# A two-layer graph network: nine more row-fetched tiles per layer, an earlier sum of statistics, and surplus gathers that keep their row numbers in the first layer

### What does this kernel compute?

```python
h = relu(layernorm(x)); h = batchnorm(h, g0, b0)
for W1, b1, g, bt, W2, b2 in two layers:
    agg = segment_sum(h[src], dst, 12500)      # 212500 rows of 256 floats gathered and summed
    h = relu(batchnorm((h + agg) @ W1 + b1, g, bt))   # statistics over all nodes
    h = relu(h @ W2 + b2)
out = x + relu(h)
```

### What was edited?

Row-fetched tiles come in four of eleven groups, and from group 6 on; groups 24 to 31, which had none, have them too. That makes 69 such groups of 197 per layer in place of 60: 6, 9, 14, 17, 20, 22, 25, 28, 31, 33, ... 190, 193, 196. The byte offsets of the first 24 groups' rows get a plane of their own. The early statistics cover 92 blocks in place of 94 and are aggregated behind group 193 of the loop in place of behind group 195. The last group of the walk has no filler matmuls. The surplus gathers keep their real row numbers in layer 0 and are marked as beyond the table only at the start of layer 1's walk, once layer 0's have landed.

```diff
-SP_EVERY = 3
-SP_GROUPS = [g for g in range(3 * SP_EVERY, NGR, SP_EVERY) if not PLAIN <= g < 32]
+SP_TILES, SP_IN = 4, 11
+SP_GROUPS = [6, 9] + [g for g in range(14, NGR) if g * SP_TILES % SP_IN < SP_TILES]
...
-BN_EARLY = NB - 4
+BN_EARLY = NB - 6
...
-        sp_src = edge_ints[:, NG * G:NG * G + NC_G * P].rearrange("p (c e) -> p c e", e=P)
+        sp_src = edge_ints[:, NG * G:NG * G + (NC_G + 1) * P].rearrange("p (c e) -> p c e", e=P)
...
-                        sp_src[g % P:g % P + 1, g // P, at_lane:at_lane + SP_AT], engines=(mybir.EngineType.SP,),
+                        sp_src[g % P:g % P + 1, NC_G if g < PLAIN else g // P, at_lane:at_lane + SP_AT], engines=(mybir.EngineType.SP,),
...
-            setup(pool.tensor_scalar(sp_src, src_rows[:, :, (G - 1) * P:G * P], float(ROW_BYTES), None, ALU.mult))
+            setup(pool.tensor_scalar(sp_src[:, 0:NC_G, :], src_rows[:, :, (G - 1) * P:G * P], float(ROW_BYTES), None, ALU.mult))
+            setup(pool.tensor_scalar(sp_src[:, NC_G, :], src_rows[:, 0, (G - 1) * P:G * P], float(ROW_BYTES), None, ALU.mult))
...
-                    if layer == 0 and g == NGR:
+                    if layer == 1 and g == NGR:
                         pool.wait_ge(rest_marked, 1)
...
-                        limits = dict(bounds_check=NPAD - 1, oob_is_err=False) if g >= NGR else {}
+
+                        limits = dict(bounds_check=NPAD - 1, oob_is_err=False) if layer == 1 and g >= NGR else {}
...
-                              fill=not (layer == 0 and g in SET_TAKEN)).then_inc(groups_done, 1)
+                              fill=g < NGR - 1 and not (layer == 0 and g in SET_TAKEN)).then_inc(groups_done, 1)
...
                 dve.wait_ge(src_ready, 1)
+                for slot in range(R - 2, R):
+                    for j in range(G):
+                        dve.wait_ge(tile_landed[slot][j], last_landed(0, slot, j))
                 dve.tensor_scalar(rest, rest, beyond[:, 0:1], None, ALU.add).then_inc(rest_marked, 1)
...
-                    sum_early()
+                        if g == NGR - 4:
+                            sum_early()
...
             begin_walk(0)
-            mark_rest()
             walk(0)
             dense(0)
             begin_walk(1)
+            mark_rest()
             walk(1)
```

More of the change, by code:

```diff
@@ L80 @@
 SELF_FIRST = 16
-PERIOD = math.lcm(SP_EVERY * SP_BUFS, R)
+PERIOD = SP_IN * R
 ALIKE = 32
@@ L107 @@
 assert E - N + FIRST_NODE + NODE_TOL <= NGR * GE and STEP + 2 * REACH < 2 ** SHIFTS
-assert BLOCKS_REACHED[SP_GROUPS[2]] <= SELF_FIRST and BLOCK_END[BN_EARLY - 1] + 4 < NGR and len(BLOCKS_AFTER[NGR - 1]) == 2 and max(len(x) for x in BLOCKS_AFTER[:NGR - 1]) == 1
+assert BLOCKS_REACHED[SP_GROUPS[2]] <= SELF_FIRST and BLOCK_END[BN_EARLY - 1] + 4 <= NGR - 4 and len(BLOCKS_AFTER[NGR - 1]) == 2 and max(len(x) for x in BLOCKS_AFTER[:NGR - 1]) == 1
 assert max(PREP_AT[0]) < PLAIN - R and max(PREP_AT[1]) < P - R
@@ L326, in build @@
         POOL_SETUP = 7
-        POOL_ROWS = POOL_SETUP + 1
+        POOL_ROWS = POOL_SETUP + 2
         SETUP_CHECKED = 19
@@ L819, in fetch_rows @@
                     _, found = nc.values_load_multi_w_load_instructions(
-                        sp_src[g % P:g % P + 1, g // P, at_lane:at_lane + SP_AT], engines=(mybir.EngineType.Activation,),
+                        sp_src[g % P:g % P + 1, NC_G if g < PLAIN else g // P, at_lane:at_lane + SP_AT], engines=(mybir.EngineType.Activation,),
                         min_val=0, max_val=(N - 1) * ROW_BYTES, skip_runtime_bounds_check_because="every source is a node")
@@ L1106, in prep @@
                     dve.wait_ge(pool_setup, POOL_ROWS)
-                    for at_lane, end in ((32, 64), (64, P)) if c == 0 else ((0, P),):
-                        step(dve.tensor_scalar(sp_src[at_lane:end, c, :], tmp[at_lane:end, (G - 1) * P:G * P], float(ROW_BYTES), None,
-                                               ALU.mult))
+                    step(dve.tensor_scalar(sp_src[:, c, :], tmp[:, (G - 1) * P:G * P], float(ROW_BYTES), None, ALU.mult))
                 elif stage == SHIFTS + 2:
@@ L1253, in walk @@
                         dve.sem_inc(src_plain, NC_G)
-                        dve.wait_ge(windows_loaded, 16 * sum(WINDOW_DMAS))
                     with dve.Fori(0, NG) as g:
@@ L1270, in walk @@
                     dve.wait_ge(pairs_added, (layer + 1) * NALL + 2)
+                    if layer == 0:
+                        dve.wait_ge(windows_loaded, 16 * sum(WINDOW_DMAS))
                     for b in range(NB):
```

### What did one profiled run look like?

How to read it: one execution, slowest core, us unless ns; L and a number is a source line. 1 busy time by engine, 2 the same in 40 slices (tenths; PEclk the granted TensorE clock), 3 DMA queues, 4 the chain that set the end, 5 groups by cost and what they waited for, 6 DMA issues and landing times.

```text
span 4147.5 us, 72565 instructions
## 1 busy us (share of the span) xinstructions
PE 3488.9 (84%) x15086; PEld 2564.4 (62%) x15086; DVE 1471.1 (35%) x3331; ACT 300.7 (7%) x708; POOL 3086.0 (74%) x3227
## 2 busy tenths in 40 slices
PE   2878888798898898898888888888888888888878
PEld 1656656566666666666666656666666665666656
DVE  8852354322222222223552222222222222222237
ACT  5300000000000000000343000000000000000007
POOL 3777777777777777777777777777777777777776
PEclk9989999899999999999999999999999999999999
DMA  9333333444444434444243433334343343344337
GB/s 308 100 108 111 109 102 105 110 111 111 111 111 111 111 110 111 111 110 111 86 135 109 110 107 111 111 111 111 111 111 110 111 111 110 110 111 111 111 104 230
DMA packets 253783, 487.35 MB, mean 118 GB/s; under 512 B 76269, under 2 KB 155497, under 8 KB 253331
## 3 DMA queue, kind: packets, MB, share of 16 engines
q0 software_dynamic: 153696, 397.70, 34.3%
q1 hardware_dynamic: 83708, 77.02, 6.2%
q10 hardware_dynamic: 15927, 7.90, 1.0%
HBM read 466.05 MB, written 38.49 MB: 122 GB/s over the span
## 4 chain that ended last, share of the span: by engine, by line
POOL 68%; issue 22%; PE 4%; DVE 3%; DMA 2%; ACT 1%; SPq 0%; DVEq 0%; POOLq 0%
POOL rows L521 68%; PE mm_ps L743 3%; DMA rows<-in_x 1%; PE agg_ps L609 1%; ACT acc L780 1%; DVE ln_stats L885 0%; DVE work L1292 0%; DVE acc L1298 0%; DMA rows<-node_rows,edge_ints 0%; DMA node_rows<-acc 0%; PE mm_ps L654 0%; PE set_ps L612 0%; DMA acc<-in_x 0%; PE mm_ps L575 0%; PE tr_ps L575 0%
## 5 line engine op out<-in xcount | busy, mean ns | idle before, releaser
L521 POOL DMA_INDIRECT rows<-node_rows,edge_ints x3202 | 3065.3, 957 | 988.1 <-issue 974.6
L609 PE MATMUL agg_ps<-rows,onehot 128*128 128x257 f32 (+1 forms) x6064 | 1976.0, 411 | 520.2 <-DMA rows<-node_rows,edge_ints 504.1
L609 PEld LDWEIGHTS agg_ps<-rows,onehot 128*128 128x128 f32 x6064 | 1021.3, 191 | 1162.1 <-DMA rows<-node_rows,edge_ints 1017.7
L612 PE MATMUL set_ps<-bias_b,ident 128*128 128x256 f32 x5166 | 1542.9, 380 | 0.0
L1167 DVE SCALAR_TENSOR_TENSOR acc<-agg_ps,in_first,acc 128x257 f32 (+1 forms) x394 | 191.0, 485 | 2593.5 <-PE agg_ps L609 2579.2
L612 PEld LDWEIGHTS set_ps<-bias_b,ident 128*128 128x128 f32 x5166 | 986.0, 191 | 137.8
L1050 DVE TENSOR_TENSOR onehot<-dst_all,lane_ps 128x1024 f32<-128x1024 f32 x394 | 476.7, 1210 | 1.5 <-issue 1.5
L793 ACT ACTIVATE bn_root<-bn_var 128x2 f32<-128x2 f32 x3 | 0.6, 203 | 3702.8 <-DVE bn_var L1026 3702.8
L654 PE MATMUL mm_ps<-work,w_a 128*128 128x128 f32 x1568 | 237.1, 285 | 14.1 <-DVE work L1177 10.6
L654 PEld LDWEIGHTS mm_ps<-work,w_a 128*128 128x128 f32 x1568 | 214.9, 193 | 40.0 <-DVE work L1177 13.6
L743 PE MATMUL mm_ps<-w_b,work 128*128 128x256 f32 x784 | 181.0, 393 | 27.6 <-ACT work L853 17.0
(11 more groups left out here) (162 smaller groups left out, 783.6 us busy)
## 6 DMA issues: line engine op xcount, KB each, us to landing
work<-node_rows SPq DMA_DIRECT2D x7680, 1.0 KB
work<-node_rows ACTq DMA_DIRECT2D x7680, 1.0 KB
rows<-node_rows,edge_ints POOLq DMA_INDIRECT x3202
node_rows<-acc SPq DMA_DIRECT2D x27, 896.0 KB, 8.3
acc<-in_x SPq DMA_DIRECT2D x13, 896.0 KB, 11.7
rows<-in_x SPq DMA_DIRECT2D x13, 896.0 KB, 7.3
out<-acc SPq DMA_DIRECT2D x13, 896.0 KB
acc<-in_x SPq DMA_DIRECT2D x1, 768.0 KB
```

The source lines that it names most:

```text
L521: pool.indirect_dma_start(tile_of(slot, j, D), None, tables[layer][:, :], bass.IndirectOffsetOnAxis(src_all[:, g * G + j:g * G + j + 1], 0 ...
L609: mm = pe.matmul(to, lanes_of[:, t, :], at_tile, start=(t == 0), stop=(t == FILLED[g] - 1))
L612: pe.matmul(set_ps[:, 0:D], ident[:, :], bias_b[layer][:, :], start=True, stop=True)
```

### What were the times without the change?

| | |
|---|---|
| time, median of 3 runs | 4153.98 us (4151.67 to 4154.21) |
| profiled execution, its own time | 4149.25 us |
| its span | 4147.5 us |
| PE busy | 3488.9 us (84%) |
| DVE busy | 1471.1 us (35%) |
| POOL busy | 3086.0 us (74%) |
| chain that ended last | POOL 68%, issue 22%, PE 4%, DVE 3%, DMA 2% |
| DMA traffic | 487.35 MB, mean 118 GB/s |
| POOL's waits for the table stores | 11.6 us in two, the longer 6.2 us |

### What happened to the run time?

New time over old: 1.0203, so slower.

The changed kernel took 4233.91 us (median, 4229.04 to 4241.52) against 4151.15 us (4147.46 to 4154.21) for the kernel before in the same runs: a ratio of 1.0203, 95% interval 1.0192 to 1.0214. That is 83 us slower, where 38 us faster had been forecast.

The account below looks back on a forecast made before the run. The prediction took the kernel to be bound by GpSimd issuing gathers back to back. From 4154 us it took 22.7 for gathers and 16 for walk ends, added 1 for contention: 4116 us, 4101 to 4136 eight times in ten.

Parts of the forecast that it names:

- The step that failed: SyncE and ScalarE queues: a row tile costs about 25.7 us and fits into 26.5 us, 0.8 us to spare.
- The gain from gathers: GpSimd: 9 gathers fewer per layer, 18 in all, at 1.26 us each, saving 22.7 us.
- The ends of the walks: End of each layer's walk: PE finishes 7 to 9 us earlier after the last gather; 8 taken, 16 in all.
- the early aggregates: End of each walk: two aggregates, 5.3 us with neighbours, delay the last sum; moved earlier, they fall into VectorE's idle time.
- the filler matmuls: Between the last group's last tiles: they add some 2.5 us at a slow clock and are dropped.
- the forecast had 1 us: Table stores of layer 0: surplus gathers now moving real rows cost 1 us by contention, given back.
- strongest rival: Row queues take over 28 us per tile, PE then GpSimd wait: about 4175 us; slower by over 0.2% 0.05.

### Why was the prediction wrong?

**The main cause.** The change fetches the eighth tile of 69 groups per layer, not 60, row by row with 64 small DMAs on each of two queues, SyncE's and ScalarE's. That asks for such a row tile every 26.5 us of gathers, and the two queues together bring one only every 27.9 us in the first walk, 27.5 in the second, once they issue without pauses. From then on the row tiles set the length of both walks: TensorE waited 423.0 us for them and GpSimd 113.6 us for TensorE. With the old 60 tiles and everything else as changed, the kernel took 4147.2 us against 4151.0 for the kernel before; with the new pattern alone, 4248.1 us.

**The step that failed.** The forecast took the cost of a row tile as its period less the queue's wait, 29.0 - 3.3 = 25.7 us, and found that it fits into 26.5 us "with only 0.8 us to spare". The 25.7 us were read correctly (bursts of 25.4 and 25.8 us), but they are the time of a burst (a queue's two offset loads and 64 issues for one tile) behind a pause. Already then the last row landed 5.2 us behind the last issue: the sequencers issued faster than the rows came in. On ScalarE's queue a row's packet started 1.1 us behind its issue at the start of a burst and 3.2 us behind at its end, and the pause of about 3 us let that lag drain. Without it the lag stays at 8.5 to 10.5 us, the last landing is 12.6 us behind, the issue instructions get longer (in one burst the median went from 228 to 256 ns), and the bursts last 27.3 and 27.8 us. The kernel before shows this once itself: its tiles of groups 33 and 36 were issued back to back, the second in bursts of 27.5 and 28.0 us with the last landing 10.8 us behind. I had read the waits of one queue and no landing.

**What fills up.** It isn't bytes. With gathers of half the bytes the bursts stayed at 27.4 and 27.7 us, with row DMAs of half the bytes at 27.1 and 27.7. With SyncE's rows left out, ScalarE's bursts fell to 25.7 us, its packets started 1.0 us behind their issue throughout, its last row landed 1.4 us behind, and the kernel took 4128.2 us. So the limit is one stage common to both queues; it takes, as an estimate, about 27.5 / 128 = 0.21 us per row DMA. Of the Trainium skill, "DMA: Bandwidth & Descriptors", section "Issuing engines are not separate DMA queues", says that DMAs from the two queues run on the same 16 DMA engines and interleave there; the run with one queue alone fits that, 25.7 against 27.8 us. The same page, section "Why a DMA increments its semaphore by 16 and not by 1", says that the number of engines follows from the dimensions of the access pattern as the instruction carries it, that a pattern with none over 1 (its example is a [1, 1] scalar) goes to one engine, and that DMAs from these queues take the lowest-numbered ones; it also says that the sequencer then writes the rest of the semaphore's count at once. The trace agrees with one engine per row DMA: the instructions carry [1,1] elements of 1024 bytes, and the 128 row DMAs of a tile (groups 95 to 185 of the first walk) make 251 to 256 recorded updates of their semaphore, two each. With one engine out of 16 for all 128 rows, a mean DMA share of 0.40 beside a full queue would be no riddle. But the traces don't name the engine of a packet. The packets of both queues took 447 us in the 900 us from 1000 us on, half of one engine's time if it was one. So whether the stage is that engine's handling of descriptors or the making of descriptors stays open. Whether the number of gathers, rather than their bytes, takes part in it wasn't tried.

**The gain from gathers.** The forecast took 22.7 us off for 18 gathers fewer. Their price and number were right: 0.96 + 0.30 us, 18 fewer. Where the queues keep up most of it is there. With row tiles in 7 of 20 groups, 12 gathers fewer, the kernel was 16.4 us faster than the kernel before (4142.1 against 4158.5). Of this the rest of the change brings 3.8 us by itself, as the run with the old pattern shows, which leaves some 12.6 us for the gathers, 15 by their price. With ScalarE's rows alone, half of each row tile left out, a single run took 4128.2 us at the full pattern, 30 us less than the kernel before.

**The ends of the walks.** The forecast gave them 16 us, 8 per layer, since the early aggregates (5.3 us) and the filler matmuls stood in the chain there. Both did, and both left it. With the old pattern and all else as changed, the time from the issue of a walk's last gather to its last sum fell from 12.3 to 4.8 us in the first walk, 7.6 us, and from 8.1 to 5.4 us in the second, 2.8 us. So the term held at the first end and was mis-sized at the second, where only 8.1 us had stood behind the last gather's issue and 5.4 us still do, 4.0 of them the gather's own way to its landing. The landing at 1999.85 us, where the chain turned from GpSimd to TensorE, belongs to the last gather of the group before the last; the walk's last one was issued only at 2007.12 us. Of the gain 1.8 us went again between the last table store and the next layer's gathers (the forecast had 1 us); I put that down to the 88 surplus gathers that now move rows beside the stores, which isn't tested. In the medians everything but the pattern brought 3.8 us (4151.0 to 4147.2, an interval of about 1 to 9 us). The traces of these two kernels differ besides by 3 ns per gather, 945 against 948 ns, and why isn't shown.

**The other side.** The forecast's sentence on its strongest rival named the right mechanism, queues that take over 28 us per tile so that TensorE and GpSimd wait for rows, but gave it 4175 us and a chance of 0.05. Both were bad. Its own two products, 69 x 28.7 = 1980 us per layer against 197 x 9.7 = 1911 us, differ by 69 us per layer, which is far more than the 21 us it added in all. And 0.8 us of slack, against a cost that had been seen only behind pauses, didn't bear a chance of 0.05. What it came to: ScalarE starts group 14's tile only at 204.1 us, beside its own work on the nodes, and from group 25's on runs with no pause over 0.8 us, 63 bursts of 27.8 us from 312.6 to 2061.5 us. The first walk's last sum is taken at 2071.0 us, 52 us later than the 2019.4 us of before.

### What carries over to other kernels?

A queue's spare time can't be filled up on the strength of its busy time in bursts. Look at the time from the last issue to the last landing: if it is longer than that of a queue with room (here 1.4 us with one queue, 5.2 us with two), or if the delay from issue to packet grows within a burst, the pauses are draining a backlog, and the sustained cost is higher than the burst's. Count small DMAs issued from two queues together, as they were limited together here; near such a limit try the step just below it first, since the loss beyond it is spread over the whole walk.

### What did the runs show of the hardware?

- Row DMAs of 1 KB or of 512 bytes on SyncE and ScalarE together went at 128 per 27.5 us or so, 0.21 us each. Whether all DMA traffic, the gathers' above all, ran at 56 or at 106 GB/s from 1000 to 1900 us made no difference to that.
- The backpressure shows in the issue instruction (on ScalarE's queue in the first walk, groups 95 to 185, a mean of 239 ns becomes 268 ns; single ones take up to 617 ns), not as a wait of the queue; the view of waits has no line for it. The chain of waits shows it as ACTq.
- A gather of half the bytes takes GpSimd as long to issue. From 1000 to 1900 us 692 of them were busy 654.24 us, 0.95 us each, against 680.27 us for 721 in the kernel before, 0.94 us each.
- TensorE's granted clock over that stretch fell from 1.00 to 0.90 of the full 2.4 GHz where it waited for row tiles, and was 1.00 again with ScalarE's rows alone; it went with the waits. They were waits for rows, so a slower TensorE isn't what made them.
